# An adaLN block on eight cores: the order of joins, looks, scores, a gate row and residuals is changed

## The diff under test

On ScalarE and VectorE the copy and the join of a unit's first head move from the front of the next unit to the end of their own, ahead of the look; unit 0 now looks at one tile and unit 1 at two. The scores of the second query tile for units 2, 3 and 5 move to the front of the unit before, ahead of the pending product. The gate row moves behind the second value tile and to another bank. Two modulation scalings on ScalarE come later (one out of the value evictions into unit 0, one to unit 0's end). Residuals 0 and 1 and their moments move from the front of a unit to the end of the one before. Four warming transposes go. Some GpSimd steps change places.

```diff
 # TensorE
-            keep_warm(WARM_KEYS)
             values(0)
-            gate_rows(0, SC[0])
             values(1)
-            pe.wait_ge(gate_done, 1)
+            gate_rows(0, PJ)
             scores(1, 0)
...
                 if u == 0:
+                    pe.wait_ge(gate_done, 1)
                     projection(2, 0, 1)
                     projection(2, 1, 3)
+                if u == 1:
+                    scores(2, 1)
+                if u == 2:
+                    scores(3, 1)
+                if u == 4:
+                    scores(5, 1)
+                    flag_turn(0)
                 if u:
                     pv(u - 1, 1, 0)
                     pv(u - 1, 1, 1)
                 if u == 1:
                     projection(3, 1, 7)
-                    scores(2, 1)
                 if u == 2:
...
-                    scores(3, 1)
...
                 if u == 4:
-                    flag_turn(0)
                     output(0, range(0, 2))
...
-                if 2 <= u < 6:
+                if u in (2, 4, 5):
                     scores(u + 2, 1)
 # ScalarE
             v_his(0)
+            v_his(1)
             gate_copy(0)
-            v_his(1)
             mod_scaled(GB)
             v_his(2)
-            mod_scaled(SB)
             v_his(3)
             for u in range(7):
-                if u:
-                    lower_half(u - 1, 0)
                 weights_hi(u, 0, 0)
...
                 if u == 0:
-                    mod_scaled(CB)
+                    mod_scaled(SB)
...
                 if u == 0:
                     proj_hi(3, 0)
+                lower_half(u, 0)
+                if u == 0:
+                    mod_scaled(CB)
                     look(0)
+                elif u == 1:
                     look(1)
+                    look(2)
                 elif u < 6:
...
-            lower_half(6, 0)
             weights_hi(7, 0, 0)
...
 # VectorE
-                if u:
-                    join_halves(u - 1, 0)
-                if u in (5, 6):
-                    residual(u - 5)
-                if u == 6:
-                    moments(0)
                 weights_lo(u, 0, 0)
                 weights_lo(u, 0, 1)
                 row_recips(u + 1, 0)
+                if u == 4:
+                    group_flag(0)
+                    row_maxima(5, 1)
...
+                join_halves(u, 0)
...
+                if u in (4, 5):
+                    residual(u - 4)
+                if u == 5:
+                    moments(0)
...
-                if u == 1:
-                    split_lo(3, 1)
...
-                join_halves(6, 0)
                 weights_lo(7, 0, 0)
...
 # GpSimd: zero_point(4) from unit 5 to unit 4
             zero_point(9)
+            second_norm(1)
             zero_point(10)
-            second_norm(1)
```

More of the change, by code:

```diff
@@ L48 @@
 WIDE = 64
-WARM_START, WARM_ROWS, WARM_SCALE, WARM_NORM, WARM_KEYS = 84, 2, 8, 16, 4
+WARM_START, WARM_ROWS, WARM_SCALE, WARM_NORM = 84, 2, 8, 16
 def use_of(pair, qk):
@@ L467, in gate_rows @@
                 if g == 0:
-                    pe.wait_ge(exp_done, 2)
+                    pe.wait_ge(gate_step, 1)
                 pe.wait_ge(diag_done, g + 1)
@@ L848, in gate_copy @@
                 act.wait_ge(gate_mm, g + 1)
-                act.activation((gate_b if g else gate_a)[:, :], PVB if g else SC[0], ACT.Copy).then_inc(gate_done, 1)
+                act.activation((gate_b if g else gate_a)[:, :], PVB if g else PJ, ACT.Copy).then_inc(gate_done, 1)
             def normalise2(half):
@@ L979, in _ @@
             tanh_of(0, 2)
+            look(9)
             hidden_hi(0, 2)
-            look(9)
             tanh_of(0, 3)
+            look(10)
             hidden_hi(0, 3)
-            look(10)
             tanh_of(0, 4)
@@ L1263, in _ @@
                     proj_lo(2, 1)
-                if u == 4:
-                    group_flag(0)
+                if u == 1:
+                    row_maxima(2, 1)
+                if u == 2:
+                    row_maxima(3, 1)
                 if u:
@@ L1270, in _ @@
                     proj_lo(3, 1)
-                    row_maxima(2, 1)
                 if u == 2:
                     take_columns(GB)
-                    row_maxima(3, 1)
                 if u == 3:
@@ L1285, in _ @@
                 if u == 0:
+                    split_lo(3, 1)
                     proj_lo(3, 0)
+                join_halves(u, 0)
                 if u == 2:
                     take_columns(SB)
+                if u in (4, 5):
+                    residual(u - 4)
+                if u == 5:
+                    moments(0)
                 if u < 3:
                     row_maxima(u + 2, 0)
-                if 2 <= u < 6:
+                if u in (2, 4, 5):
                     row_maxima(u + 2, 1)
-                if u == 1:
-                    split_lo(3, 1)
                 if u == 6:
@@ L1313, in second_part @@
                 gated(0, 3, general, 3)
+                group_look(1)
                 residual(2)
-                group_look(1)
                 gated(0, 4, general, 4)
@@ L1540, in _ @@
                     bias_x(1)
+                    zero_point(4)
                 if u == 5:
                     attended(4)
-                    zero_point(4)
                 if u == 6:
```

## The program it belongs to

```python
h = layernorm(x) * (1 + ca) + sa                 # x: 8 x 512 x 512; sa..gb: six rows of silu(c) @ wmod
q, k, v = heads(h @ Wq + bq), heads(h @ Wk + bk), heads(h @ Wv + bv)      # 8 heads of 64
x = x + ga * (softmax(q k^T / 8) v @ Wo + bo)
h = layernorm(x) * (1 + cb) + sb
gate, up = qlinear(h, wq_gate, s_gate), qlinear(h, wq_up, s_up)           # int32 weights - 128, scaled
x = x + gb * qlinear(silu(gate) * up, wq_down, s_down)                    # 512 -> 1408 -> 512
```

## Where the time went without the edit

| what | us |
|---|---|
| time, median of 3 runs (lowest, highest) | 218.91 (218.83, 219.18) |
| the profiled execution's own time | 218.48 |
| its span on the slowest core | 216.6 |
| TensorE busy, share of the span | 188.4, 87% |
| VectorE busy | 123.4, 57% |
| ScalarE busy | 114.5, 53% |
| GpSimd busy | 107.1, 49% |

### Profiler output for the unedited kernel

The page is one execution under the profiler, slowest core; times in us unless marked ns, Lnnn a source line. Parts: engine busy times, 40 slices in busy tenths (PEclk is TensorE's granted clock), DMA queues, the critical chain, the costliest instruction groups (busy, mean ns, idle before and its releaser), DMA issues.

```text
span 216.6 us, 3205 instructions; the slowest of 8 cores (213.5 to 216.6 us)
## 1 busy us (share of the span) xinstructions
PE 188.4 (87%) x1188; PEld 159.6 (74%) x1188; DVE 123.4 (57%) x221; ACT 114.5 (53%) x234; POOL 107.1 (49%) x151
## 2 busy tenths in 40 slices
PE   6997999599797858977698965899798999999992
PEld 6996687267685647865576745899598989999881
DVE  0586979406585787576737786653557512445312
ACT  2055385427978666486739677766526400444300
POOL 1103000898132449685946569858695732333420
PEclk9999999979999996699879999999999999999999
DMA  4999999970540077440404040000000001100011
GB/s 77 262 296 326 304 318 213 293 247 2 150 141 3 2 179 256 141 152 0 145 0 145 3 147 0 3 2 0 0 3 0 0 3 48 48 3 0 0 50 56
DMA packets 8562, 21.76 MB, mean 100 GB/s; under 512 B 864, under 2 KB 864, under 8 KB 8544
## 3 DMA queue, kind: packets, MB, share of 16 engines
q1 hardware_dynamic: 8544, 21.52, 32.9%
HBM read 20.47 MB, written 1.05 MB: 99 GB/s over the span
## 4 chain that ended last, share of the span: by engine, by line
PE 51%; DVE 21%; ACT 12%; POOL 5%; issue 5%; DMA 3%; SPq 1%; DVEq 0%; ACTq 0%; POOLq 0%
PE banks L616 14%; PE banks L636 5%; PE banks L635 5%; PE banks L446 4%; ACT square_out L843 4%; PE banks L485 4%; PE banks L499 3%; PE banks L548 3%; DVE negmax L1085 3%; PE banks L530 3%; PE banks L511 3%; DMA xr<-x 3%; ACT wmod_stage L830 2%; PE banks L512 2%; DVE wmod_stage L1045 2%
## 5 line engine op out<-in xcount | busy, mean ns | idle before, releaser
L1372 POOL TENSOR_SCALAR pr<-pr,rinv 128x512 f32<-128x512 f32 x32 | 24.2, 771 | 31.0 <-DVE rinv L1090 31.0
L616 PE MATMUL banks<-h_hi,w_ff 128*128 128x256 f32 x176 | 28.4, 283 | 0.0
L616 PE MATMUL banks<-h_lo,w_ff 128*128 128x256 f32 x176 | 28.3, 283 | 0.0
L816 ACT ACTIVATE pt_hi<-banks 128x512 fp32r<-128x512 f32 x32 | 19.0, 596 | 15.5 <-PE banks L499 15.4
L1494 POOL TENSOR_TENSOR g_lo<-g,g_hi 128x256 fp32r<-128x256 f32 x22 | 16.2, 735 | 21.3 <-ACT g_hi L885 21.3
L1085 DVE TENSOR_REDUCE negmax<-banks 128x2 f32<-128x1024 f32 x16 | 19.2, 1218 | 10.4 <-PE banks L485 10.4
L511 PE MATMUL banks<-pt_hi,v_sb 128*128 128x256 f32 x64 | 18.1, 314 | 7.9 <-DVE a L1109 7.9
L1098 DVE TENSOR_TENSOR pt_lo<-banks,pt_hi 128x512 fp32r<-128x512 f32 x32 | 21.6, 684 | 5.9 <-ACT pt_hi L816 5.7
L616 PEld LDWEIGHTS banks<-h_hi,w_ff 128*128 128x128 f32 x176 | 24.4, 191 | 0.2
L616 PEld LDWEIGHTS banks<-h_lo,w_ff 128*128 128x128 f32 x176 | 24.3, 192 | 0.0
L810 ACT ACTIVATE pr<-banks,negmax 128x512 f32<-128x512 f32 x32 | 22.0, 689 | 3.0 <-DVE negmax L1085 3.0
(11 more groups left out here) (138 smaller groups left out, 389.3 us busy)
## 6 DMA issues: line engine op xcount, KB each, us to landing
w_raw<-w_ffn SPq DMA_DIRECT2D x11, 768.0 KB, 6.0
wmod_stage<-wmod SPq DMA_DIRECT2D x4, 1024.0 KB, 17.6
wmod_stage<-wmod SPq DMA_DIRECT2D x8, 256.0 KB, 8.3
xr<-x SPq DMA_DIRECT2D x4, 256.0 KB, 5.1
w_stage<-w_q SPq DMA_DIRECT2D x2, 512.0 KB, 7.6
w_stage<-w_k SPq DMA_DIRECT2D x2, 512.0 KB, 9.5
w_stage<-w_v SPq DMA_DIRECT2D x2, 512.0 KB, 13.4
w_stage<-w_o SPq DMA_DIRECT2D x2, 512.0 KB, 12.5
```

The source lines that it names most:

```text
L616: mm = pe.matmul(bank[:, j * HALF:(j + 1) * HALF], lhs, rhs, start=(n == 0), stop=(n == KT * parts - 1))
L816: act.activation(pt_hi[:, w, 2 * jj:2 * jj + 2, :], TB[n % 2].rearrange("p (j s) -> p j s", s=HALF), ACT.Copy).then_inc(pt_hi_done, 1)
L1372: pool.tensor_scalar(row_, row_, rinv[:, u % 2, n:n + 1], 1.0, ALU.mult, ALU.mult)\
```

## A guess before measuring

TensorE was taken to bound the kernel from about 165 us on, with a loop over TensorE, ScalarE and VectorE before that. Gains of 2.5 + 4 + 1 + 0.5 = 8 us gave 211.0 us, between 207.5 and 215.5.

## On the chip

Faster: a run takes 5.5% less time than it did.

The changed kernel takes 206.82 us (median of 4 runs, 206.44 to 206.92) against 218.87 us for the kernel before: a ratio of 0.9445, 95% interval 0.9429 to 0.9462, so 12.05 us less.

The account below looks back on a forecast made before the run.

Parts of the forecast that it names:

- The join term: At each unit's front, TensorE's join waits of 7.9 us go; 2.5 us counted as gain, look and flag still delaying.
- The step that failed: Near 81 us, scores at the front shorten the starved stretch ahead of the clock's fall to 0.6; 0.5 us.
- The front: In the front, the gate row's 2.2 us wait goes and transposes run at 52.4 instead of 56.43 us: 4 us.
- Residuals and moments a unit earlier: Second norm starts about 1.5 us sooner; 2.5 us of TensorE waits hang on it, 1 us counted.
- The rival for the slower side: Ahead of units 1 and 2, scaling and looks starve the transposes' ring, clock falls longer: 220 us; slower had chance 0.05.

## Looking back

### Why the prediction was right in direction and too small in size

The main cause of the 12.05 us is that two moves open one loop together. The joins of a unit's first head ahead of ScalarE's looks, and the second-tile scores at a unit's front (with the flag that moves along with them), put alone on the kernel before, take it from 218.73 to 212.45 us (ratio 0.9706, 6.4 us): over half of the gain. The joins alone gave 2.6 us. Behind an early join TensorE reached the next unit sooner but stood there, 3.13 us in one case, because an exponential waited 3.33 us for row maxima of scores that were still computed late; with the scores moved as well that exponential started 3.1 us earlier and TensorE's wait was 1.09 us.

- **The join term (2.5 us of 7.9 us of waits counted) was about right for the joins alone, for another reason.** The forecast said that the look would still delay the next eviction and that a flag, coming no earlier, would hold unit 4. With the joins alone the gain was 2.6 us, and the flag did hold TensorE, for 2.1 us. But in the changed kernel the flag's transpose moves forward too, which the forecast left out, and no wait for it is left on the slowest core. The larger refill was the wait for GpSimd's division, which the late scores set; it grew from 2.3 to 4.1 us. That the size came out is partly luck.
- **The step that failed: the scores were counted as 0.5 us.** The forecast saw in them only a shorter starved stretch ahead of one fall of the clock. That fall did not get shorter: on the slowest core TensorE stood at 0.50 for some 6 us, as before, behind 3.8 us of waits where 3.3 stood. The scores gain otherwise, as the other half of the loop. On top of the joins they gave 3.8 us (6.4 less 2.6), of which between nothing and some 1.4 us may be the flag's, and taking them alone out of the changed kernel cost 2.5 us. Together the two terms stood at 3.0 us in the sum and measured 6.4.
- **The front (the gate row behind the second value tile and two scalings later, 4 us) was right as a lead and wrong as a gain.** The transposes behind the value tiles were forecast at 52.4 us and ran at 52.18, though parts of that sum missed both ways: a value tile took 2.7 to 2.9 us and not 3.1, scores and gate row 2.5 and not 1.9, eviction and difference 1.6 and not 1.3. But with the old front put back the changed kernel took 208.01 us, only 1.2 us more. The scaling moved to unit 0's end made unit 1's first eviction start 3.5 us behind its transposes (1.1 us with the old front), and VectorE came late behind it. On two cores whose clock fell in neither kernel up to there, a lead of 2.7 us at unit 0 was 0.2 us at unit 2. On seven of eight cores of the changed kernel the clock fell near there besides, on the slowest to 1.2 GHz from 76 to 82 us.
- **Residuals and moments a unit earlier, for the second norm (1 us), were too small.** Taken out together with GpSimd's late reordering, they cost some 3 us by two runs, and 2.6 us by cores whose clock didn't fall. The forecast left out that the second norm on GpSimd now stands ahead of a zero point: the stretch from the second norm's first half to its second half fell from 31.8 to 29.9 us, and rose to 31.5 us with these steps undone. How much each of the late steps holds was not separated.
- **The rival for the slower side** (scaling and looks at the ends of units 0 and 1 starve the transposes, the clock falls again for longer, and the front's gain is eaten, 220 us) had the right place for part of it: the scaling and look at unit 0's end took most of the front's lead. The two looks at unit 1's end held nothing up, as the eviction behind them waited 0.91 us for its transposes, and the fall of the clock was as long as before, not longer. The rest of the change gained elsewhere.

That the forecast still came within 4.2 us is partly luck: the front was counted 2.8 us too high, the scores and the late steps some 2 to 3 us too low each.

The terms don't add up to the result, and this is itself a finding. Joins and scores undone one at a time cost 3.6 and 2.5 us, undone together some 9 us in a single run. With the scores first, TensorE has work while a join is late; with the join early, it needs no such work. So each covers for part of the other, and a single undo understates both. The waits show this only in part: the waits for joins grew by 1.4 us when the scores were undone as well, and the rest came with a lower clock (a mean of 0.968 against 0.986 to 1.0). The Trainium skill, Perfetto Trace Analysis, section Optimization Strategy, advises to find the engine's gaps, see which instruction releases each, and make that dependency start sooner or finish faster. The trace agrees for the join, whose waits went from 7.9 to 1.3 us, but with that done alone three other waits grew by 4.5 us (1.8 for the division, 1.1 for the flag, 1.6 for a projection's low part).

### What to carry to other kernels

In a loop over several in-order engines, a wait that goes is only worth the distance to the wait that ends next: ask what TensorE meets after it, and follow that chain back (here division, exponential, row maxima, scores) before counting either part or all of it. Test moves of such a loop in pairs as well as singly, on the old kernel and not only by undoing them on the new one, since parts that cover for each other look small one at a time. A lead at an early stage isn't a gain until it is seen at the last stage.

### What the runs showed of the hardware that was not expected

On seven of the eight profiled cores of the changed kernel the granted clock fell to 1.2 GHz (0.50) around the start of unit 2. On the slowest it fell with three waits of TensorE of 1.09, 1.59 and 1.09 us, none of them long. On core 0 it stayed at 2.4 GHz with the same three waits. So the waits alone don't decide it, and these runs leave open what does. The price can be read between the two cores. At the lower level eight transposes took 1.94 us, at the upper 1.06. Core 0 was 0.7 us ahead of the slowest core at unit 2's first transposes (75.68 and 76.42 us) and 2.7 us ahead at unit 3's (84.71 and 87.43 us): the fall cost 2.0 us, of a difference of 2.8 us in the spans (201.8 and 204.6 us). So two cores with the same program and the same waits differed here by more than the front was worth (1.2 us), and a move is better judged on cores whose clock stayed up in both kernels.
